# The Newton step of the row statistics on ScalarE, with their store on its queue, and new lists for phase 1 and the set-up

## The edit

The Newton step and the store move to ScalarE, on whose queue the store is issued. The step is written in `ACT.Identity` instructions (scale * x + bias), with the negated half variance made in parallel with Ln. Nothing is computed on fewer or more elements. SyncE's `load_stat` counts a new semaphore between its two waits.

```diff
             @of_existing
-            def store_stat(s):
-                sp.wait_ge(stat_ready, s.count(1, 1))
-                sp.dma_start(stat_dram[...], mv[:]).then_inc(stat_stored, 16)
-
-            @of_existing
             def load_stat(s):
-                if s.i in (0, 3):
-                    wait(sp, xt_scaled, s.count(2, -2))
-                    sp.wait_ge(stat_stored, s.count(16, 16))
-                else:
-                    sp.wait_ge(stat_stored, s.count(16, 16))
-                    wait(sp, xt_scaled, s.count(2, -2))
+                wait(sp, xt_scaled, s.count(2, -2))
+                sp.sem_inc(stat_free, 1)
+                sp.wait_ge(stat_stored, s.count(16, 16))
...
             @of_existing
-            def rstd_guess(s):
-
+            def deviation(s):
+                n = s.count(5, 0)
                 act.wait_ge(mv_ready, s.count(1, 1))
-                act.activation(lnv[:], mv[:, 1:2], ACT.Ln, bias=eps[:]).then_inc(lnv_ready, 1)
-                act.wait_ge(lnv_ready, s.count(1, 1))
-                act.activation(rs0[:], lnv[:], ACT.Exp, scale=-0.5).then_inc(rs0_ready, 1)
+                act.activation(half_var[:], mv[:, 1:2], ACT.Identity, scale=-0.5,
+                               bias=minus_half_eps[:]).then_inc(newton, 1)
+                act.activation(lnv[:], mv[:, 1:2], ACT.Ln, bias=eps[:]).then_inc(newton, 1)
+                act.wait_ge(newton, n + 2)
+                act.activation(rs0[:], lnv[:], ACT.Exp, scale=-0.5).then_inc(newton, 1)
+                act.wait_ge(newton, n + 3)
+                act.activation(rs1[:], rs0[:], ACT.Identity, scale=rs0[:]).then_inc(newton, 1)
+                act.wait_ge(newton, n + 4)
+                act.activation(rs2[:], rs1[:], ACT.Identity, scale=half_var[:],
+                               bias=three_halves[:]).then_inc(newton, 1)
+                act.wait_ge(newton, n + 5)
+                act.activation(mv[:, 1:2], rs0[:], ACT.Identity, scale=rs2[:]).then_inc(stat_ready, 1)
+                act.wait_ge(stat_ready, s.count(1, 1))
+                act.dma_start(stat_dram[...], mv[:]).then_inc(stat_stored, 16)
...
             @of_existing
-            def deviation(s):
-                dve.wait_ge(rs0_ready, s.count(1, 1))
-                dve.scalar_tensor_tensor(out=rs1[:], in0=mv[:, 1:2], scalar=EPS, in1=rs0[:],
-                                         op0=ALU.add, op1=ALU.mult).then_inc(newton, 1)
-                dve.wait_ge(newton, s.count(2, 1))
-                dve.scalar_tensor_tensor(out=rs2[:], in0=rs1[:], scalar=-0.5, in1=rs0[:],
-                                         op0=ALU.mult, op1=ALU.mult).then_inc(newton, 1)
-                dve.wait_ge(newton, s.count(2, 2))
-                dve.scalar_tensor_tensor(out=mv[:, 1:2], in0=rs2[:], scalar=1.5, in1=rs0[:],
-                                         op0=ALU.add, op1=ALU.mult).then_inc(stat_ready, 1)
```

The lists of all five engines for the set-up, phase 1 and the passage to phase 2 are in a new order. SyncE's, at its start and in its loop:

```diff
             load_ada(0)
             load_cond()
+            load_x(p0.seq(0))
             load_ada(1)
-            load_x(p0.seq(0))
             load_ada(2)
             load_ada(3)
             load_raw("kd", raw_kd, wkd_t)
-            store_stat(p0.seq(0))
+            load_x(p0.seq(1))
+            load_raw("11", raw11, wq_t[0])
+            load_raw("21", raw21, wq_t[2])
             load_stat(p0.seq(0))
...
             def pair_step(p):
+                store_unit(last, 3)
+                load_x(farther.seq(1))
+                store_kv(last.seq(1))
                 store_q(last, 2)
-                store_unit(last, 3)
                 store_q(last, 3)
-                store_kv(last.seq(1))
-                store_stat(far.seq(0))
+                load_stat(ahead.seq(1))
                 load_chunk(p)
                 store_unit(p, 0)
-                load_x(farther.seq(0))
                 load_xt(ahead.seq(1), 0)
-                load_stat(ahead.seq(1))
+                load_stat(far.seq(0))
                 load_xt(ahead.seq(1), 1)
+                store_q(p, 0)
+                load_x(farthest.seq(0))
                 store_unit(p, 1)
-                store_q(p, 0)
-                load_stat(far.seq(0))
-                store_stat(far.seq(1))
                 store_kv(p.seq(0))
+                load_xt(far.seq(0), 0)
                 store_q(p, 1)
                 store_unit(p, 2)
-                load_xt(far.seq(0), 0)
                 load_xt(far.seq(0), 1)
-                load_x(farther.seq(1))
```

TensorE's and ScalarE's loops of phase 1:

```diff
             def pair_step(p):
                 latent(p, 0)
-                k_transposes(last.seq(1))
                 latent(p, 1)
                 q_part(p, A11_B11, range(HALF))
                 q_part(p, A12_B21, range(HALF))
+                q_part(p, S1_T1, range(0, 2))
                 kv(p.seq(0))
-                q_part(p, S1_T1, range(HALF))
-                q_part(p, S2_T2, range(HALF))
-                q_part(p, S4_B22, range(0, 2))
+                q_part(p, S1_T1, range(2, 4))
+                q_part(p, S2_T2, range(0, 2))
                 k_transposes(p.seq(0))
-                q_part(p, S4_B22, range(2, 4))
+                q_part(p, S2_T2, range(2, 4))
+                q_part(p, S4_B22, range(HALF))
                 q_part(p, S3_T3, range(HALF))
                 kv(p.seq(1))
                 q_part(p, A22_T4, range(HALF))
+                k_transposes(p.seq(1))
...
             def pair_step(p):
-                h_high(p.seq(1), 1)
-                v_high(last.seq(1))
+                kt_high(last.seq(1))
+                deviation(far.seq(1))
                 unit_high(last, 3)
-                kt_high(last.seq(1))
-                ckvt_high(p)
                 s_high(p, 0)
-                rstd_guess(far.seq(0))
                 s_high(p, 1)
+                ckvt_high(p)
+                s_high(p, 2)
                 snapshot(p, 0)
-                s_high(p, 2)
                 unit_high(p, 0)
...
                 s_high(p, 3)
-                unit_high(p, 1)
                 snapshot(p, 2)
-                kt_high(p.seq(0))
-                rstd_guess(far.seq(1))
+                deviation(farther.seq(0))
                 modulate(ahead.seq(1), 0)
+                h_high(ahead.seq(1), 0)
                 unit_high(p, 2)
-                h_high(ahead.seq(1), 0)
+                v_high(p.seq(1))
                 modulate(ahead.seq(1), 1)
+                h_high(ahead.seq(1), 1)
```

More of the change, by code:

```diff
@@ L543, in _ @@
-            load_ada(5)
-            store_stat(p0.seq(1))
-            load_stat(p0.seq(1))
             load_xt(p0.seq(0), 1)
             load_x(p1.seq(0))
+            load_raw("kv", raw_kv, wkv_t)
+            load_raw("12", raw12, wq_t[1])
+            load_raw("22", raw22, wq_t[3])
+            load_ada(4)
+            load_ada(5)
+            load_stat(p0.seq(1))
             load_xt1()
+            load_x(p1.seq(1))
             load_ada(6)
             load_ada(7)
-            load_x(p1.seq(1))
@@ L588, in _ @@
+            store_unit(p1, 2)
             store_q(p1, 1)
-            store_unit(p1, 2)
-            store_stat(p3.seq(1))
             load_xt(p3.seq(0), 0)
+            load_xt(p3.seq(0), 1)
             load_stat(p3.seq(0))
-            load_x(p4.seq(1))
-            load_xt(p3.seq(0), 1)
             def pair_step(p):
-                last, ahead, far, farther = p.moved(-1), p.moved(1), p.moved(2), p.moved(3)
+                last, ahead, far, farther, farthest = p.moved(-1), p.moved(1), p.moved(2), p.moved(3), p.moved(4)
+                store_unit(last, 3)
+                load_x(farther.seq(1))
+                store_kv(last.seq(1))
@@ L630, in _ @@
             store_kv(p14.seq(1))
-            load_v(r0.seq(0))
+            load_q(r0.seq(0))
+            load_chunk(p15)
             store_unit(p14, 3)
[L633 to L637, removed]
+            load_wo(A11_B11)
             store_kv(p15.seq(0))
             store_unit(p15, 0)
-            load_wo(A11_B11)
+            load_kt(r0.seq(0))
+            store_q(p14, 3)
+            load_wo(A12_B21)
             store_q(p15, 0)
-            load_wo(A12_B21)
-            load_q(r0.seq(1))
+            load_v(r0.seq(0))
             store_unit(p15, 1)
             load_kt(r0.seq(1))
+            load_q(r0.seq(1))
             load_wo(S1_T1)
+            store_unit(p15, 2)
+            store_kv(p15.seq(1))
             store_q(p15, 1)
+            load_q(r1.seq(0))
+            load_v(r0.seq(1))
             load_kt(r1.seq(0))
-            load_q(r1.seq(0))
-            store_unit(p15, 2)
             load_wo(S2_T2)
+            store_q(p15, 2)
+            load_kt(r1.seq(1))
+            load_q(r1.seq(1))
             load_wo(S4_B22)
-            load_q(r1.seq(1))
-            load_kt(r1.seq(1))
+            store_q(p15, 3)
             load_v(r1.seq(0))
-            store_kv(p15.seq(1))
             store_unit(p15, 3)
-            store_q(p15, 2)
-            store_q(p15, 3)
             load_residual(r0)
-            load_v(r1.seq(1))
             load_q(r2.seq(0))
```

(214 more changed lines are left out.)

295 lines of the change are left out of this document (134 added, 161 removed).

## What the kernel has to compute

```python
proj = t_emb @ W_ada.T + b_ada
scale, shift = (proj[:, :C], proj[:, C:])
mu = jnp.mean(x, axis=-1, keepdims=True)
var = jnp.mean(jnp.square(x - mu), axis=-1, keepdims=True)
h = (x - mu) * jax.lax.rsqrt(var + LN_EPS)
h = h * (1.0 + scale[:, None, :]) + shift[:, None, :]
q = h @ Wq.T                  # 16 heads of 64
c_kv = h @ Wkd.T              # 256 latent features
k, v = c_kv @ Wku.T, c_kv @ Wvu.T   # 4 heads of 64
q, k = rope(q), rope(k)
attn = softmax(q @ k.T / 8)   # no entry is masked at 128 tokens
return x + (attn @ v) @ Wo.T
```

## Baseline

| | |
|---|---|
| median of 3 runs | 1132.86 us |
| the profiled execution | 1129.38 us, span 1127.6 us |
| busy: TensorE, VectorE, ScalarE, GpSimd | 1038.7, 853.2, 726.8, 745.3 us |
| TensorE idle before 160 us | 48.1 us |
| TensorE idle before the sums of VectorE's `add_snapshot`, 0 to 600 us | 22.0 us, 13 times |

### Profiler output for the unedited kernel

The page is one execution under the profiler, slowest core; times in us unless marked ns, Lnnn a source line. Parts: engine busy times, 40 slices in busy tenths (PEclk is TensorE's granted clock), DMA queues, the critical chain, the costliest instruction groups (busy, mean ns, idle before and its releaser), DMA issues.

```text
span 1127.6 us, 20323 instructions
## 1 busy us (share of the span) xinstructions
PE 1038.7 (92%) x5664; PEld 862.4 (76%) x5664; DVE 853.2 (76%) x1470; ACT 726.8 (64%) x2138; POOL 745.3 (66%) x630
## 2 busy tenths in 40 slices
PE   4378999998999998999988999999999999999997
PEld 2256877787877777778867888888888888888886
DVE  1778999999999999898686666766667766667662
ACT  1545555555645555565387777777777787778771
POOL 0297868786877767788346665567665667665664
PEclk9878999999999999999999999999999999999999
DMA  7835676657666776765898444334344234344321
GB/s 263 325 116 161 200 217 197 200 192 219 195 172 214 214 204 179 201 185 181 297 355 333 151 168 148 103 124 167 130 167 140 100 133 167 130 167 140 132 85 57
DMA packets 86085, 203.87 MB, mean 181 GB/s; under 512 B 12816, under 2 KB 31376, under 8 KB 83600
## 3 DMA queue, kind: packets, MB, share of 16 engines
q1 hardware_dynamic: 85312, 203.10, 54.9%
q10 hardware_dynamic: 720, 0.14, 0.1%
HBM read 129.77 MB, written 73.43 MB: 180 GB/s over the span
## 4 chain that ended last, share of the span: by engine, by line
PE 52%; DVE 15%; issue 7%; DMA 7%; POOL 4%; ACT 3%; SPq 1%; DVEq 0%; ACTq 0%; POOLq 0%
PE bank L950 40%; PE bank L942 7%; DVE a_lo L1788 3%; PE bank L1109 2%; PE bank L1110 2%; POOL xt L693 2%; DVE rs L1807 2%; DVE bank L1854 2%; DMA xin<-x_in 2%; POOL h L693 1%; DVE kvout L1788 1%; DVE bank L1877 1%; DMA q_dram<-q_out 1%; DVE stats L1795 1%; DMA cut_raw<-wo_t 1%
## 5 line engine op out<-in xcount | busy, mean ns | idle before, releaser
L950 PE MATMUL bank<-w_hi,a_hi 128*128 128x512 f32 x896 | 365.2, 408 | 49.7 <-DVE bank L1877 22.0
L950 PE MATMUL bank<-w_hi,a_lo 128*128 128x512 f32 x896 | 353.7, 395 | 0.0
L950 PE MATMUL bank<-w_lo,a_hi 128*128 128x512 f32 x896 | 352.8, 394 | 0.0
L950 PEld LDWEIGHTS bank<-w_hi,a_hi 128*128 128x128 f32 x896 | 169.7, 189 | 97.2 <-DVE bank L1877 27.7
L693 POOL TENSOR_TENSOR xt<-xt,stat 128x512 f32<-128x512 f32 x124 | 176.2, 1431 | 65.1 <-DMA xt<-x_t 47.2
L950 PEld LDWEIGHTS bank<-w_hi,a_lo 128*128 128x128 f32 x896 | 169.6, 189 | 37.6
L693 POOL TENSOR_TENSOR probs<-probs,rsum 128x512 f32<-128x512 f32 x128 | 132.7, 1042 | 96.5 <-DVE rsum L1964 96.4
L950 PEld LDWEIGHTS bank<-w_lo,a_hi 128*128 128x128 f32 x896 | 170.1, 190 | 28.7
L1511 ACT ACTIVATE probs<-bank,negmax 128x128 f32<-128x128 f32 x512 | 181.0, 372 | 9.1 <-DVE negmax L1958 8.1
L693 POOL TENSOR_TENSOR a_lo<-y,a_hi 128x512 fp32r<-128x512 f32 x96 | 124.0, 1292 | 85.9 <-ACT a_hi L1346 85.9
L1366 ACT ACTIVATE h<-xt,mod_now 128x128 f32<-128x128 f32 x240 | 99.1, 484 | 76.5 <-POOL xt L693 36.0
(11 more groups left out here) (98 smaller groups left out, 2084.2 us busy)
## 6 DMA issues: line engine op xcount, KB each, us to landing
kv_dram<-kvout SPq DMA_DIRECT2D x32, 768.0 KB, 3.6
xin<-x_in SPq DMA_DIRECT2D x32, 512.0 KB, 5.7
q_dram<-q_out SPq DMA_DIRECT2D x64, 256.0 KB, 2.9
q_in<-q_dram SPq DMA_DIRECT2D x32, 512.0 KB, 5.3
kt_in<-kv_dram SPq DMA_DIRECT2D x32, 512.0 KB, 3.6
x_res<-x_in SPq DMA_DIRECT2D x16, 1024.0 KB, 7.2
out<-x_res SPq DMA_DIRECT2D x32, 512.0 KB, 6.1
xt<-x_t SPq DMA_DIRECT2D x62, 256.0 KB, 4.8
```

Source lines behind the costliest of these rows:

```text
L950: last = pe.matmul(acc, a, w, start=(not adds and first and m == 0), stop=(final and m == 2), skip_group_check=adds)
```

## A guess before measuring

It took VectorE's list, which delays a nearly full TensorE, as phase 1's limit; relieved, TensorE's own work remains. From 1132.9 us it took 19 (loop) and 3 (set-up), near 1111 us, range 1100 to 1126.

## On the chip

The edit saved 1.6% of the run time.

The change makes the kernel a little faster, by less than 2% but clear of the noise: 1116.19 us in the median of 4 runs against 1132.5 us (1129.32 to 1135.5), an estimated ratio of 0.9844 with a 95% interval of 0.9812 to 0.9877. Three of the 4 runs took 1116.08 to 1117.24 us and one 1106.56 us; that one was not profiled, and why it was 10 us faster is not known. The profiled execution took 1117.24 us, its span 1115.4 us.

A forecast was written before the change was run, and what follows sets the result against it.

The forecast's parts named there:

- VectorE's list was what delayed TensorE in the loop: Phase 1, 160 to about 530 us: most of TensorE's idle time, about 27 us over the stage, ends on VectorE sums.
- 19 us won out of 27: Phase 1 loop: of TensorE's about 27 us idle, 19 come back; new order and ScalarE's chain leave waits.
- The set-up: Between 40 and 80 us, TensorE busy 21.31 of 40 us: earlier statistics and loads may shorten it, counted as 3 us.
- The price on ScalarE: ScalarE: four more single-column instructions of about 0.2 us and an issue, near 1.3 us a sequence, with 45% idle.
- The way to the slower side: ScalarE's six steps precede high parts TensorE awaits: 1.3 us in 32 sequences, 42 us, ending at 1148; slower 0.07.
- The attention stage: Attention stage after phase 1: its lists stay nearly as they are, so it gives nothing.

## Looking back

### Why the prediction was right in its total and wrong in its parts

The main cause of the measured outcome is the move of the Newton step and of the statistics store off VectorE and SyncE, and it is worth twice what was measured: alone, with all lists in their old order, the kernel took 1099.21 us, 33 us less than the 1131.97 us of the kernel before measured beside it. The new lists around it give back 17 us, so that the whole change ends at 1116.19 us. In the table, pairs of sequences are timed by an instruction of VectorE that occurs once a pair (the low part of the latent product).

| from, to | before | the move alone | the whole change |
|---|---|---|---|
| start to pair 1, us | 118.7 | 111.1 | 101.4 |
| pair 1 to pair 15, us | 422.9 | 398.5 | 430.3 |
| pair 15 to the end, us | 586.0 | 586.3 | 583.8 |

Point by point:

- The prediction said that VectorE's list was what delayed TensorE in the loop. The runs bear this out. VectorE was busy for 317.59 of 340 us in 160 to 500 us and had three instructions of 2.4 us together in each sequence for the Newton step. With the step on ScalarE and the store on its queue, in the old order of all lists, TensorE's idle time in these 340 us falls from 24.3 to 6.7 us and a pair from 31.16 to 29.16 us. No run parts the step from the store, which also left SyncE's queue free of the 76.1 us that it had stood before it. The traces speak for VectorE's list: before, 16.5 of TensorE's 24.3 idle us ended on VectorE's sums (`add_snapshot`), and VectorE waited for loads for only 1.8 us in these 340 us, with the step and the store moved as well. The forecast of 19 us won out of 27 had the right size for this: pair 1 to 15 got 24.5 us shorter.
- The step that failed is that this gain would appear in the change as made ("I take 19 of the 27 us"). The loop did not win 19 us, it lost 7.3. The prediction let the new order leave 8 of the 27 us of waits; the new order is 31.8 us slower from pair 1 to 15 than the old one with the same move in it (430.3 against 398.5 us). TensorE's old list put the transposes of k behind ten blocks of other work (a block is one product of three matmuls, about 0.7 us) after the k and v product they wait for (first sequence of a pair), or behind four blocks and half a latent product (second); the new list puts both behind four blocks, about 2.8 us. In that time ScalarE must write v's high part and VectorE rotate k. TensorE waited there 23.8 us in 160 to 500 us. With the step and the store back on VectorE and SyncE, in the new lists, it waited there 50.3 us; with the move in the old lists, 2.2 us.
- Of these 31.8 us the runs explain about a third. With the transposes of each second sequence put back behind the next pair's first latent half the kernel took 1111.21 us, and TensorE's waits at these transposes were gone; with the two loads of x also put behind the store of k and v, 1105.88 us, and pair 1 to 15 took 420.6 us, 9.7 less. The other 22 us stay open: all five lists differ, and no run here takes them apart. One suspect is plain in the traces and was not tested: with the second sequence's transposes put back, TensorE still waited 14.0 us in 160 to 500 us, every time at the first sequence's, which kept four blocks in front of them instead of ten. Two runs show that it isn't one buffer: with the store of k and v issued first, its landing fell from 6.5 to 3.3 us and the kernel took 11 us more than with the whole change; with k rotated before v is split, so that k does not wait for the store in its own chain, it took 1123.75 us and the wait was still 19.5 us.
- The set-up was the term that was mis-sized: 3 us were counted, 17.3 came. The move alone gives 7.6 of them, all between pair 0 and pair 1: before, TensorE stood 4.6 us there for a sum that VectorE had placed behind a wait for x and behind a Newton step. The new lists give the other 9.7 us. SyncE's queue loaded x of the second sequence at 21.87 us, behind a wait for the first statistics to come back from DRAM; the new one does so at 10.22 us, ahead of that wait, as its timeline in the kernel after shows:

```profile
9.74 0.43 SPq L446 DMA_DIRECT2D raw_kd<-wkd_t  x1
10.22 0.43 SPq L383 DMA_DIRECT2D xin<-x_in  x1
10.69 0.95 SPq L446 DMA_DIRECT2D raw<-wq_t  x2
20.03 0.33 SPq L400 DMA_DIRECT2D stat<-stat_dram  x1
```

The statistics of the second sequence follow (loaded back at 34.78 instead of 46.09 us), GpSimd begins to normalize the part of it that lies in `h` at 47.72 us instead of 54.39, and pair 0 comes at 74.0 instead of 81.6 us. This link was read from the traces of before and after; no run moved that load alone, and the load alone is not enough: in the new lists with the step and the store back on VectorE and SyncE it went at 10.71 us, but these statistics were stored only at 33.29 us, where the whole change stores them at 27.28, and pair 0 came at 86.6 us. The 9.7 us need both the new order and the move.

And the points that held, or nearly:

- The price on ScalarE, forecast as 1.3 us a sequence with the issue of the store, was somewhat low: its six instructions are busy for 1.75 us (35.0 us for 20 sequences) where Ln and Exp took 0.49, which is 1.26 us more, and the issue takes 0.36 us on top. The four new instructions take 0.29 to 0.39 us each and not 0.2. The way to the slower side, 1.3 us on TensorE's path for each of 32 sequences, did not occur: in the old lists TensorE's idle time with the move is 6.7 us in 340 in all.
- The attention stage gave almost nothing, as said: from its first exponential to the end it took 564.7 us before, 564.9 with the move alone and 560.6 with the whole change. The stretch from pair 15 to that exponential took 21.3, 21.4 and 23.2 us. No run takes these 2 to 4 us apart.

The forecast of 1111 us was 5 us off because two errors met, which is luck: the move was worth 33 us and not 22, and the lists cost 17 us that were not in the sum. With the move in them the new lists are 17 us slower than the old ones. Without it they took 1179.02 us, 47 us more than the old ones, a part of it for the places that were chosen for the Newton step and the store.

The granted clock has a share. With the whole change TensorE's wait at the transposes is one gap a pair, of 1.0 to 3.7 us. In the 3 us behind it the granted clock was 0.50 to 0.61 after six of the ten gaps and 1.00 after the other four, the two shortest among these. The stretches around the wait at 304.8 to 307.0 us of the kernel after (window, length, PE, PEld, DVE, ACT, POOL, clock, DMA share, GB/s):

```profile
303.00:306.00 3.00, 1.76 (x8) 1.12 (x6) 0.26 (x1) 0.67 (x3) 0.97 (x1) 1.00 0.67 157
306.00:309.00 3.00, 1.98 (x8) 1.67 (x9) 2.97 (x8) 2.93 (x9) 1.02 (x1) 0.69 0.14 50
309.00:312.00 3.00, 3.00 (x22) 3.00 (x21) 3.00 (x6) 2.19 (x7) 2.84 (x3) 0.75 0.14 43
312.00:315.00 3.00, 3.00 (x26) 2.96 (x26) 2.95 (x5) 0.67 (x2) 2.84 (x3) 1.00 0.86 109
```

A mean of 0.69 or 0.75 is a mix of the two levels, 2.4 and 1.2 GHz. Over 160 to 500 us TensorE was busy for 29.5 us a pair with the whole change (315.64 / 340 x 31.82) and for 28.6 us with the move alone (333.31 / 340 x 29.16), for the same matmuls. So, by busy times in which the ends of matmuls are modelled, of the 2.66 us that a pair takes longer 0.95 are slower work and 1.71 idle time. Putting the transposes later took the longest wait from 3.7 to 2.1 us and the mean clock of the stretch from 0.97 to 1.00, and TensorE's busy time to 29.0 us a pair (317.01 / 340 x 31.07): by the same reckoning, most of the 0.75 us that a pair became shorter came that way. The Trainium skill, page "TensorE: Matmul & The Clock Gate", Part 1, says that a gate lets only a part of the clock pulses through once TensorE has been idle. The rows here agree: 0.69 and 0.75 behind the gap, 1.00 ahead of it and again from 312 us on.

### What to carry to other kernels

When an engine in the loop is over 90% busy and its small dependent instructions can go to one that is 55% busy, move them, and time the move in the old order first: here that version was 17 us faster than the one with lists made anew. Look in a new order for every pair of "product, then its consumer on the same engine" and count how much work stands between them. A wait at whose end a DMA stands may have other roots: an edit that halved the landing of the named store and one that took it out of the chain left the wait in place.

### What the runs showed of the hardware

Short VectorE instructions with two inputs from SBUF were dear beside a busy GpSimd. In the kernel before, in 160 to 500 us, nearly all of the Newton step's one-column instructions took either about 0.16 us or 1.0 to 1.3 us. At 38 us, with GpSimd idle from 34.8 to 51.8 us, the three took 0.15, 0.16 and 0.16 us. VectorE and GpSimd in one such place (timelines, start us, us):

```profile
297.81 1.27 DVE L1807 SCALAR_TENSOR_TENSOR rs<-mv,rs 128x1 f32<-128x1 f32 x1
299.12 0.16 DVE L1810 SCALAR_TENSOR_TENSOR rs<-rs,rs 128x1 f32<-128x1 f32 x1
299.31 1.16 DVE L1813 SCALAR_TENSOR_TENSOR mv<-rs,rs 128x1 f32<-128x1 f32 x1
```

```profile
297.30 6.39 POOL L693 TENSOR_TENSOR xt<-xt,stat 128x512 f32<-128x512 f32 x4
```

GpSimd ran four elementwise instructions back to back there, in 6.39 us. The one before them took 1.30 us, and the long ones of VectorE are nearly as long. The Trainium skill, page "SBUF — State Buffer", section "SBUF: two separate sides", says that VectorE with two SBUF inputs and GpSimd lock one pair of ports against each other for a whole instruction, where the one of GpSimd reads SBUF. The trace agrees: 52.2 us for 65 instructions of one column, 0.8 us each on average. ScalarE's took 0.20 to 0.39 us each in the same surroundings, here in the kernel after:

```profile
296.47 0.28 ACT L1336 ACTIVATE lnv<-mv,eps 128x1 f32<-128x1 f32 x1
296.78 0.20 ACT L1338 ACTIVATE rs<-lnv 128x1 f32<-128x1 f32 x1
297.02 0.29 ACT L1340 ACTIVATE rs<-rs 128x1 f32<-128x1 f32 x1
297.35 0.39 ACT L1342 ACTIVATE rs<-rs,three_halves,half_var 128x1 f32<-128x1 f32 x1
```

So the arithmetic of one column was cheaper on ScalarE here, and its price steady: the means over 20 sequences are 0.20 to 0.39 us too.
